# Attention outputs of four chunks as column groups of one bank, the projection as row groups of 32, and another order at the opening of the experts

## The edit

The within and across products write 32 rows per chunk, so that all four chunks stand under each other in one bank (`heads_at`), and v and state are held once. The output is split into `o_hi` and `o_lo` over 128 columns, and the projection becomes three terms per chunk, each on the chunk's 32 rows; the four chunks of a tile are projected into four banks. `keep` has six matmuls, not five. VectorE takes four low halves of weights, not two. In the opening the engines' orders change.

```diff
-        k_tok, v4 = sb("k_tok", [P, NCH, HS]), sb("v4", [P, NT, NCH, NQ, QD])
+        k_tok, v_tok = sb("k_tok", [P, NCH, HS]), sb("v_tok", [P, NT, NCH, QD])
-        state = sb("state", [HS + 1, NCH, NQ, QD])
+        state = sb("state", [HS + 1, NCH, QD])
-        att = [(m0, m1, up_ps[1], m2, acc[0], acc[1]), (up_ps[2], acc[1], up_ps[0], up_ps[0], acc[0], acc[1])]
+        att = [(m0, m1, up_ps[1], m2, acc[1]), (up_ps[2], acc[1], up_ps[2], up_ps[2], acc[1])]
-        proj_at = (((m0, 0), (m0, 1), (m2, 0), (acc[0], 0)), ((m0, 0), (m0, 1), (m2, 0), (m2, 1)))
+        proj_at = (((m0, 0), (acc[0], 0), (m2, 0), (up_ps[0], 0)), ((m0, 0), (acc[0], 0), (m2, 0), (acc[1], 0)))
+        heads_at = [slice(c * QD, (c + 1) * QD) for c in range(NCH)]
-        BY_DVE = ((2, 1), (3, 1))
+        BY_DVE = ((1, 0), (2, 1), (3, 1), (4, 1))
...
# GpSimd
-            for c, k in parts[:6]:
+            for c, k in parts[:4]:
                 split_low(c, k)
...
# ScalarE
-            for i in range(2):
-                front_o(0, i)
+            front_o(0)
             split(0, 0)
...
             split(0, 1)
-            front_o(1, 0)
+            front_o(1)
             split(1, 0)
-            front_o(1, 1)
+            split(1, 1)
             front_lgt(0)
-            split(1, 1)
             split(2, 0)
+            split(2, 1)
             front_exp(0)
...
             gelu(0, 1)
-            split(2, 1)
+            high(0, 0)
+            high(0, 1)
+            gelu(0, 2)
             front_gate(0)
-            gelu(0, 2)
             split(3, 0)
+            gelu(0, 3)
             split(3, 1)
-            high(0, 0)
-            gelu(0, 3)
-            high(0, 1)
             split(4, 0)
...
# TensorE
-            def front_within(p, i):
+            def front_within(p):
...
-                for c in (2 * i, 2 * i + 1):
-                    pe.matmul(att[p][OUTS + i][:, tokens[c]], v4[:, p, c].rearrange("p k j -> p (k j)"), scores[:, c, :],
-                              start=c % 2 == 0, stop=False)
+                for c in range(NCH):
+                    pe.matmul(att[p][OUT][heads_at[c], 0:P], v_tok[:, p, c, :], scores[:, c, :], start=True, stop=False)
-            def front_across(p, i):
+            def front_across(p):
...
+                for c in range(NCH):
+                    mm = pe.matmul(att[p][OUT][heads_at[c], 0:P], state[:, c, :], q_t[:, tokens[c]], start=False, stop=True)
...
-            def front_proj(p, i):
+            def front_proj(p):
...
-                    mm = pe.matmul(projected(p, c), o_st[:, tokens[c]], w_st[:, :], start=False, stop=last)
+                for n, (o, w) in enumerate(((o_hi, w_hi), (o_hi, w_lo), (o_lo, w_hi))):
+                    for c in range(NCH):
+                        mm = pe.matmul(projected(p, c), o[heads_at[c], :], w[heads_at[c], :], start=False, stop=n == 2)
...
# TensorE, down
                     pe.wait_ge(gatet_done, t + 1)
+                elif u == 0:
+                    pe.wait_ge(ln1.done, X1_DVE + NCH)
...
# TensorE, opening
                 up(0, 1)
                 up(0, 2)
+                up(0, 3)
                 front_gatet(0)
-                for u in range(3, 5):
-                    up(0, u)
+                up(0, 4)
+                up(0, 5)
                 down(0, 0)
                 down(0, 1)
-                for u in range(5, 8):
-                    up(0, u)
+                up(0, 6)
+                up(0, 7)
                 front_x1t(1, range(NCH))
...
# TensorE, front
-            keep(5, up_ps[0])
+            keep(6, up_ps[1])
...
# VectorE
-            front_o(1, 0)
-            front_o(1, 1)
+            front_o(1)
+            split_low(1, 0)
             router_shift(0)
             front_moments(1, 0)
             router_gate(0)
             front_moments(1, 1)
-            split_low(*BY_DVE[0])
             low(0, 0)
-            low(0, 1)
             for i in range(2):
                 front_x1(1, i)
-            split_low(*BY_DVE[1])
+            low(0, 1)
+            split_low(2, 1)
+            split_low(3, 1)
+            split_low(4, 1)
             gate(0, 2)
```

More of the change, by code:

```diff
@@ L100, in build @@
         b_kvq, b_pre, follows = (kvq_sb[:, KH * QKV + i:KH * QKV + i + 1] for i in range(3))
-        w_st = sb("w_st", [P, C], F32R)
+        w_hi, w_lo = (sb(n, [P, C], F32R) for n in ("w_hi", "w_lo"))
         lg_t = sb("lg_t", [LG, T])
         q_t, kv_t = sb("q_t", [HS + 1, T]), sb("kv_t", [KV, T])
-        k_tok, v4 = sb("k_tok", [P, NCH, HS]), sb("v4", [P, NT, NCH, NQ, QD])
+        k_tok, v_tok = sb("k_tok", [P, NCH, HS]), sb("v_tok", [P, NT, NCH, QD])
         scores = sb("scores", [P, NCH, P])
@@ L115, in build @@
         before = sb("before", [HS, HS])
-        state = sb("state", [HS + 1, NCH, NQ, QD])
-        o_st = sb("o_st", [P, T], F32R)
+        state = sb("state", [HS + 1, NCH, QD])
+        o_hi, o_lo = (sb(n, [P, P], F32R) for n in ("o_hi", "o_lo"))
         rt_st = sb("rt_st", [P, KH, P], F32R)
@@ L152, in build @@
         FIRST_CONSTS, CONSTS = 3, 11
-        consts, v4_zeros = sem("consts"), sem("v4_zeros")
+        consts, v_zeros = sem("consts"), sem("v_zeros")
         pre_kv_ps, pre_kv_t_done, pre_tok_ps = sem("pre_kv_ps"), sem("pre_kv_t_done"), sem("pre_tok_ps")
@@ L233, in total @@
             return pre_ln[:, c, :]
-        att = [(m0, m1, up_ps[1], m2, acc[0], acc[1]), (up_ps[2], acc[1], up_ps[0], up_ps[0], acc[0], acc[1])]
-        QKV_PS, SCORES, TOKENS, STATES, OUTS = 0, 1, 2, 3, 4
+        att = [(m0, m1, up_ps[1], m2, acc[1]), (up_ps[2], acc[1], up_ps[2], up_ps[2], acc[1])]
+        QKV_PS, SCORES, TOKENS, STATES, OUT = 0, 1, 2, 3, 4
         pre_ps = (up_ps[0], up_ps[2])
@@ L331, in _ @@
                                base=0, pattern=[[-1, P]], channel_multiplier=1).then_inc(consts, 1)
-            for buf in (rt_st[:, :, :], state[:, :, :, :]):
+            for buf in (rt_st[:, :, :], state[:, :, :]):
                 zero(buf).then_inc(consts, 1)
@@ L339, in _ @@
                                base=0, pattern=[[1, P]], channel_multiplier=-1).then_inc(consts, 1)
[L341 to L344, removed]
+            pool.affine_select(out=state[:, :, :], in_=state[:, :, :], compare_op=ALU.not_equal, fill=1.0,
+                               base=-HS * (QD + 1), pattern=[[0, NCH], [1, QD]], channel_multiplier=QD).then_inc(consts, 1)
             zero(h_hi[:, RING - 1, :]).then_inc(still, 1)
@@ L366, in _ @@
                 rstd(ln1, 1, a, b)
-            for c, k in parts[6:]:
+            for c, k in parts[4:]:
                 split_low(c, k)
@@ L399, in front_tok @@
                 act.activation(k_tok[:, :, :], tokens_kv(att[p][TOKENS], 0), ACT.Copy).then_inc(tok_done, 1)
-                act.activation(v4[:, p, :, :, 0:HS], tokens_kv(att[p][TOKENS], 1).unsqueeze(2).to_broadcast([P, NCH, NQ, HS]),
-                               ACT.Copy).then_inc(tok_done, 1)
+                act.activation(v_tok[:, p, :, 0:HS], tokens_kv(att[p][TOKENS], 1), ACT.Copy).then_inc(tok_done, 1)
             def prefix_kv(i):
@@ L412, in front_state @@
                 ps = att[0][STATES][0:HS, 0:NST * HS].rearrange("p (c f) -> p c f", c=NST)
-                act.activation(state[0:HS, :, :, 0:HS], ps[:, 0:NCH, :].unsqueeze(2).to_broadcast([HS, NCH, NQ, HS]),
-                               ACT.Copy).then_inc(state_done, 1)
+                act.activation(state[0:HS, :, 0:HS], ps[:, 0:NCH, :], ACT.Copy).then_inc(state_done, 1)
                 act.activation(before[:, :], ps[:, NCH, :], ACT.Copy).then_inc(before_done, 1)
@@ L433, in prefix_tok, with front_o @@
                                pre_ps[i][:, P:2 * P].rearrange("p (c f) -> p c f", c=NCH), ACT.Copy).then_inc(pre_kv_done, 1)
[L435 to L439, removed]
+            def front_o(p):
+                act.wait_ge(ot_ps, p + 1)
+                act.activation(o_hi[:, :], att[p][OUT][:, 0:P], ACT.Copy).then_inc(ohi_done, 1)
             def front_x1(p):
@@ L489, in tile @@
                             front_gate(1)
-            act.wait_ge(v4_zeros, 2)
-            act.activation(q_t[:, :], v4[0:HS + 1, 0].rearrange("p c k j -> p (c k j)"), ACT.Identity, bias=1.0)\
-                .then_inc(ones_done, 1)
             act.wait_ge(ones_done, 1)
@@ L509, in _ @@
             act.wait_ge(wst_ps, 1)
-            act.activation(w_st[:, :], wst_ps_bank[:, C:2 * C], ACT.Copy).then_inc(wst_hi_done, 1)
-            for i in range(2):
-                front_o(0, i)
+            act.activation(w_hi[:, :], wst_ps_bank[:, C:2 * C], ACT.Copy).then_inc(wst_hi_done, 1)
+            front_o(0)
             split(0, 0)
@@ L595, in front_qkv @@
                     project(p, 0)
-                    warm(WARM[1], up_ps[2], v4[:, 0, 0].rearrange("p k j -> p (k j)"))
+                    warm(WARM[1], up_ps[2], v_tok[:, 0].rearrange("p c j -> p (c j)"))
                     pe.wait_ge(xt_in[p], 16)
@@ L647, in front_ds @@
                 if p > 0:
```

(103 more changed lines are left out.)

## The computation

```python
q, k, v = split(x @ qkv_w.T + qkv_b)                # 16 columns each
wei = where(tril, q @ k.T, 0)
att = tile(wei @ v, 16) @ proj_w.T + proj_b
x = layernorm(x + att)
gate = top4(softmax(x @ router_w.T))
shared = gelu(x @ shared_up.T) @ shared_down.T      # 2 experts of 128
routed = (gelu(x @ routed_up.T) * gate) @ routed_down.T   # 16 experts of 128
x = layernorm(x + shared + routed)
```

## Baseline

| | |
|---|---|
| time, median of 3 runs | 144.6 us (144.47 to 144.82) |
| the profiled execution | 144.74 us, span 143.0 us (cores 142.5 to 143.0) |
| granted TensorE clock | 0.98 to 1.00 of full speed |
| TensorE busy | 132.4 us (93%) |
| VectorE, ScalarE, GpSimd busy | 85.4, 71.0, 29.8 us |

### Its profile

How to read it: one execution, slowest core, us unless ns; L and a number is a source line. 1 busy time by engine, 2 the same in 40 slices (tenths; PEclk the granted TensorE clock), 3 DMA queues, 4 the chain that set the end, 5 groups by cost and what they waited for, 6 DMA issues and landing times.

```text
span 143.0 us, 2399 instructions; the slowest of 8 cores (142.5 to 143.0 us)
## 1 busy us (share of the span) xinstructions
PE 132.4 (93%) x901; PEld 117.0 (82%) x901; DVE 85.4 (60%) x202; ACT 71.0 (50%) x125; POOL 29.8 (21%) x35
## 2 busy tenths in 40 slices
PE   6999999988599989999999999999999999999920
PEld 6878878866488889888999899989998999899920
DVE  3034489296789897654577432869654545445491
ACT  5044798796953453666735534443535344444100
POOL 8100046981999300000000000004000000000040
PEclk9999999999999999999999999998999999999995
DMA  4899999200599991000000469970400000000004
GB/s 94 233 290 296 323 345 323 104 5 9 124 290 181 257 274 53 0 0 5 0 0 9 140 250 265 293 229 1 149 5 0 0 0 0 0 7 0 0 0 147
DMA packets 6363, 16.80 MB, mean 117 GB/s; under 512 B 816, under 2 KB 1840, under 8 KB 6352
## 3 DMA queue, kind: packets, MB, share of 16 engines
q1 hardware_dynamic: 6352, 16.65, 40.2%
HBM read 15.53 MB, written 1.11 MB: 116 GB/s over the span
## 4 chain that ended last, share of the span: by engine, by line
PE 76%; DVE 12%; DMA 6%; issue 2%; ACT 1%; DVEq 0%; ACTq 0%
PE up_ps L760 26%; PE m L778 17%; PE acc L778 13%; DMA gates<-gate_dram 4%; PE up_ps L567 3%; DVE h_lo L1051 3%; DVE h_gelu L1060 3%; PE up_ps L573 2%; PE acc L682 2%; PE acc L674 1%; PE m L730 1%; PE m L703 1%; DMA gate_dram<-gate_t 1%; PE m L586 1%; DVE ln_stats L922 1%
## 5 line engine op out<-in xcount | busy, mean ns | idle before, releaser
L1051 DVE TENSOR_TENSOR h_lo<-h_gelu,h_hi 128x512 fp32r<-128x512 f32 x36 | 26.8, 749 | 22.0 <-ACT h_hi L477 21.9
L477 ACT ACTIVATE h_hi<-h_gelu 128x512 fp32r<-128x512 f32 x36 | 22.6, 630 | 24.2 <-DVE h_gelu L1060 16.7
L466 ACT ACTIVATE h_gelu<-up_ps 128x512 f32<-128x512 f32 x36 | 21.2, 593 | 24.0 <-PE up_ps L760 19.7
L1060 DVE TENSOR_TENSOR h_gelu<-h_gelu,gates 128x512 f32<-128x512 f32 x32 | 24.6, 771 | 14.2 <-ACT h_gelu L466 13.7
L760 PE MATMUL up_ps<-x1t_hi,up_hi 128*128 128x512 f32 x72 | 28.8, 400 | 0.0
L760 PE MATMUL up_ps<-x1t_hi,up_lo 128*128 128x512 f32 x72 | 28.5, 396 | 0.0
L357 POOL TENSOR_TENSOR ln_rstd<-ln_var_eps,mhalf 128x2 f32<-128x2 f32 (+1 forms) x9 | 6.6, 758 | 104.0 <-DVE ln_var_eps L932 104.0
L778 PE MATMUL acc<-dn_hi,h_hi 128*128 128x256 f32 x72 | 20.6, 286 | 2.3 <-DVE h_lo L1051 2.3
L760 PE MATMUL up_ps<-x1t_lo,up_hi 128*128 128x512 f32 x72 | 22.4, 392 | 0.0
L778 PE MATMUL m<-dn_hi,h_lo 128*128 128x256 f32 x72 | 20.5, 284 | 0.0
L778 PE MATMUL m<-dn_lo,h_hi 128*128 128x256 f32 x72 | 20.5, 284 | 0.0
(11 more groups left out here) (143 smaller groups left out, 168.6 us busy)
## 6 DMA issues: line engine op xcount, KB each, us to landing
gates<-gate_dram SPq DMA_DIRECT2D x16, 512.0 KB, 7.9
gates<-up_t SPq DMA_DIRECT2D x5, 384.0 KB, 12.3
gates<-down_t SPq DMA_DIRECT2D x5, 384.0 KB, 12.7
x_t<-xt SPq DMA_DIRECT2D x4, 256.0 KB, 6.3
x_tok<-xt_prefix SPq DMA_DIRECT2D x2, 512.0 KB, 7.1
out<-out_tok SPq DMA_DIRECT2D x3, 256.0 KB, 2.7
h_gelu<-up_t SPq DMA_DIRECT2D x1, 384.0 KB, 9.2
h_gelu<-down_t SPq DMA_DIRECT2D x1, 384.0 KB, 9.6
```

Source lines behind the costliest of these rows:

```text
L466: act.activation(h_gelu[:, (NE * t + u) % NHG, :], up_ps[u % NUP][:, :], ACT.Gelu).then_inc(gelu_done, 1)
L477: act.activation(h_hi[:, u % RING, :], h_gelu[:, g % NHG, :], ACT.Copy).then_inc(hi_done, 1)
L1051: dve.tensor_tensor(h_lo[:, u % RING, :], h_gelu[:, (NE * t + u) % NHG, :], h_hi[:, u % RING, :].bitcast(F32), ALU.subtract).then_inc(lo_d ...
L1060: dve.tensor_tensor(held, held, gates[:, r, :], ALU.mult)\
```

## Expected

TensorE, nearly always busy from about 10 us, was taken as the bound, so work removed before about 54 us and shrunken opening waits count: 144.6 - 2.7 (work) - 1.5 (waits) = 140.4 us, range 139.1 to 142.6.

## Measured

New time over old: 0.9959, so close to no change.

| | before | after |
|---|---|---|
| median of 20 runs each | 145.25 us | 144.51 us |
| ratio | | 0.9959 (95%: 0.9939 to 0.9979) |
| profiled execution, span of the slowest core | 143.0 us | 143.1 us |
| median span of the two dies | 142.6 and 142.7 us | 142.3 and 142.8 us |
| TensorE busy | 132.4 us | 130.9 us |

The account below looks back on a forecast made before the run.

Parts of the forecast that it names:

- no new wait would open in the opening of the experts: Opening: with the gates' transfer earlier and two weight splits fewer on GpSimd, no new wait should open there; no time added.
- The attention's within and across products: Attention on TensorE: eight passes at about 0.25 us, two tiles from 3.94 to 1.0 us, saving 2.9 us.
- The sixth warming product: Warming matmuls on TensorE: one more adds 0.2 us, leaving 2.7 us of work saved.
- The twelve projections on row groups: Projection: twelve matmuls on 32-row groups instead of four (0.74 us), overlapping since each writes another bank, at about the old price.
- The step on the waits: Opening of the expert phase: 1.5 of 2.7 us of TensorE waits gained, the first down's new wait keeping part.
- The two waits named: TensorE idle in the opening: 1.04 us for the gates' transposes, 1.66 us for the first down; up products now stand ahead.
- The gates' transfer: Opening: the gates' 6.40 us transfer starts over a microsecond earlier.
- The strongest way to slower: Row groups run serially (3.0 us more), VectorE late for first down, other costs 0.5: 145.4 us; slower given 0.07.

## Afterwards

### Why the prediction was wrong

The forecast was 140.4 us, 4.2 us under the kernel before, with a range of 139.1 to 142.6. The kernel took 144.51 us, a ratio of 0.9959 (0.9939 to 0.9979), about 0.6 us faster. The direction was right and the size wrong.

The main cause: the gain is eaten by two waits that the change itself brings. A split is the subtraction that gives the low half of one weight chunk. Where VectorE splits three chunks ahead of the first product of a hidden tile with its gates, GpSimd splits its own at the same time; VectorE's three take 7.63 us instead of 2.69. With GpSimd's last four splits cut to 16 of 768 columns, the median spans of the two dies' cores fell from 142.3 and 142.8 us to 139.7 and 139.9. And ScalarE's first instruction, which filled the query tile with ones, moved to VectorE, which put a 1.28 us load of ScalarE's function table in front of the queries; with only that load put back to the start, the spans were 140.8 and 140.9 us. With both edits they were 138.5 and 138.7, 4.1 and 4.0 us under the kernel before. The light splits leave out most of the low halves of four weight parts, so this shows the cause and is no better version; and that 4.1 comes so near the 4.2 forecast is in part luck, since less work is done than the forecast kernel does, and the products alone saved less than was counted.

The two steps of the prediction that failed are these: that no new wait would open in the opening of the experts, and a term put at nothing, the moved first instruction of ScalarE. Point by point:

- The attention's within and across products, eight passes each, were forecast to fall from 3.94 to 1.0 us for two tiles. Tile 1's pair fell from 1.97 to 0.72, tile 0's from 2.18 to 0.78 on the chain (0.43 and 0.35): 2.65 us saved, not 2.9. Right in kind, slightly too large. The sixth warming product, put at 0.2 us, cost 0.3 (five took 1.31 us up to the next product, six 1.59). In all, the stretch from the first scores to the opening fell from 15.41 to 13.42 us where the clock stayed up, by 2.0 us; 2.7 were counted.
- The twelve projections on row groups were taken to overlap at about the old price. They do: 0.55 us for twelve, against 0.58 for four before.
- The step on the waits failed in what it left out. The two waits named, 1.04 us ahead of the gates' transposes and 1.66 ahead of the first down product, shrank to 0.64 and 0.29, 1.8 us in all, more than the 1.5 counted. But "no new wait should open there" was wrong: the first down product of a routed expert, which did not wait before, waits 1.05 us, a wait of 0.25 us opens ahead of the router's transposes, and all that the opening had gained is gone by 48.4 us (before: 48.5).
- It failed because giving VectorE two more splits was taken as relief for GpSimd, with each split priced at 0.95 us, its duration with GpSimd idle. The trace before already held the other price: the last split on VectorE took 1.44 us and the two gate products behind it 3.93 us together, all beside GpSimd's splits, against 0.68 for a gate product later on. With two splits given back to GpSimd the time was 0.9983 of the kernel before (0.9932 to 1.0034), not faster than the 0.9963 of the change as it stands on the same chip: moving subtractions between the two engines does not remove them. One sum runs through all cases: a split of each engine together takes about 2.55 us, near the 0.90 and 1.82 us that they take alone.
- The gates' transfer was to start over a microsecond earlier; it started 1.4 us later, at 37.0 us instead of 35.6. The gates' transposes ran at 34.17 us instead of 32.75, though the opening began at the same time (24.53 and 24.45). The gates came late from VectorE, again beside GpSimd: the router's first reduction began 0.37 us later, and a 128x2 addition of the second tile's norm that stands among the router's steps took 1.81 us instead of 0.19. With the table load put back the opening began 1.9 us earlier, and the transposes still came 9.6 us behind it, as in the change, against 8.3 before.
- The table load was not seen. The diff removes ScalarE's fill with ones and adds a memset on VectorE; the prediction did not ask what that first instruction had brought with it. It cost 0.84 us of waiting, and on five of eight cores a clock at half speed for about 3 us behind it, which took another 1.2 us. As the waits of the opening moved with the front, it went to the end in full.
- The strongest way to slower, row groups one after another, did not come true.

The Trainium skill, "SBUF — State Buffer", section "SBUF: two separate sides", says that VectorE and GpSimd share a pair of ports as an exclusive lock: a GpSimd instruction, or a VectorE instruction with two SBUF inputs (against a GpSimd instruction that reads SBUF) or in a two-port mode, holds it for its whole length if it starts first, and the other blocks. The sum of 2.55 us for a pair agrees with that. The 128x2 addition, which has one SBUF input, fits too: it began at 30.07 us and ended 1.81 us later, at the end of a GpSimd split that ran from 30.02 us for 1.84 us; with GpSimd idle it takes 0.17 us. Whether it ran in a two-port mode no run here shows.

One part stays open: what decides whether a core's clock falls behind the 0.84 us wait. The wait stood on all eight cores; five fell to 1.2 GHz in the changed kernel, three of eight with the light splits.

### What to carry to other kernels

Subtractions that VectorE and GpSimd did at the same time on operands in SBUF cost nearly the sum of both here (2.55 us for a pair of 0.90 and 1.82), so price such work by the sum and not by its duration beside an idle engine; look for the same instruction at two durations in the trace before, and see what the other engine did. When a change removes an engine's first instruction, ask what that instruction had loaded early: here the 1.28 us table load went to the instruction that then came first. And a wait that an opening saves is only gained if the next one down the line, here the first gated tile, is not set by something else.

### What the runs showed of the hardware

- Four products on 32 rows each, writing four banks, start within 0.01 us of each other; twelve with 256 columns take 0.55 us.
- A wait of TensorE of 0.84 us in the front was followed on five of eight cores by some 3 us at 1.2 GHz; three cores with the same wait kept 2.4 GHz. One core of another run, behind a wait of 0.53 us for an input, was granted 0.66 over 11 to 16 us too. From the scores to the opening the lower clock took 1.2 us more.
- A GpSimd subtraction of 16 columns, 0.21 us otherwise, stood for 2.81 us while VectorE ran three splits in a row: with the light splits, two of them from 37.52 us took 2.98 us on core 0, and VectorE's three ran from 37.57 us for 2.69.
- A VectorE addition of 128x2, 0.17 us with GpSimd idle, took 1.81 us beside a GpSimd split of 1.84 us.
